# Two seams of a graph layer as pipes of five-tile groups, and TensorE in the gated sum

**Profile.** One profiled execution on the slowest core, in us unless ns is written; L12 is line 12 of the kernel. 1 busy time (PEld: TensorE's weight loads), 2 busy tenths in 40 slices (PEclk: granted clock), 3 DMA queues, 4 the chain that ended last, 5 costly groups with the idle time before them and its releaser, 6 DMA issues. The chain is left out here.

```text
span 3126.6 us, 36327 instructions
## 1 busy us (share of the span) xinstructions
PE 2172.1 (69%) x9660; PEld 1607.1 (51%) x9661; DVE 1695.4 (54%) x4742; ACT 1136.9 (36%) x2965; POOL 2268.6 (73%) x4104
## 2 busy tenths in 40 slices
PE   0383471277776759999999974667778765999940
PEld 0162351144444438788888752444455544777730
DVE  8746898276688863111111255655678884233237
ACT  0121352165555521122222224666656641333310
POOL 3888888588888867888887337886578841888860
PEclk9986555598888868999999986888889985999975
DMA  1110000433333332366666322221112251111111
GB/s 60 21 40 2 6 3 2 190 105 105 105 103 103 103 67 76 114 185 204 186 207 185 114 82 65 53 53 39 36 42 53 53 27 39 20 30 23 28 17 42
DMA packets 173466, 233.41 MB, mean 75 GB/s; under 512 B 59883, under 2 KB 136686, under 8 KB 172270
## 3 DMA queue, kind: packets, MB, share of 16 engines
q0 software_dynamic: 73664, 103.00, 14.9%
q1 hardware_dynamic: 98190, 119.44, 12.2%
q10 hardware_dynamic: 1440, 9.06, 0.7%
HBM read 192.31 MB, written 39.04 MB: 74 GB/s over the span
## 5 line engine op out<-in xcount | busy, mean ns | idle before, releaser
L794 POOL DMA_INDIRECT slots_gnn<-rec_gnn,slot_row_gnn x782 | 767.5, 981 | 213.5 <-issue 140.4
L2129 POOL DMA_INDIRECT arena<-table,slot_gnn x440 | 459.0, 1043 | 201.2 <-issue 78.8
L1156 POOL DMA_INDIRECT rows_gnn<-support,slot_gnn x416 | 402.0, 966 | 100.4 <-issue 59.3
L1201 PE MATMUL banks<-rows_gnn,one_hot 128*128 128x256 f32 x832 | 306.2, 476 | 201.1 <-DMA rows_gnn<-support,slot_gnn 190.7
L1201 PEld LDWEIGHTS banks<-rows_gnn,one_hot 128*128 128x128 f32 x832 | 154.8, 221 | 334.5 <-DMA rows_gnn<-support,slot_gnn 210.1
L2597 POOL DMA_INDIRECT source_rows<-table_g,source_router x256 | 243.6, 952 | 52.0 <-issue 47.6
L772 POOL MEMSET idle<- 128x1 bf16 x2044 | 255.8, 125 | 0.8
L1685 ACT ACTIVATE hidden_private<-banks,b_private 128x256 f32<-128x256 f32 x256 | 121.2, 473 | 353.3 <-PE banks L1653 353.3
L2225 PE MATMUL banks<-weighted,one_hot 128*128 128x260 f32 x880 | 236.5, 416 | 2.7 <-DVE weighted L2319 2.7
L1653 PE MATMUL banks<-slot_xT,w_private 128*128 128x256 f32 x1024 | 228.8, 382 | 1.0 <-DVE slot_xT L1698 1.0
L1663 PE MATMUL banks<-w_private,hidden_private 128*128 128x256 f32 x1024 | 226.3, 379 | 0.0
(11 more groups left out here) (512 smaller groups left out, 3983.7 us busy)
## 6 DMA issues: line engine op xcount, KB each, us to landing
w_private<-in_w1p SPq DMA_DIRECT2D x32, 1024.0 KB
w_private<-in_w2p SPq DMA_DIRECT2D x32, 1024.0 KB
slots_gnn<-rec_gnn,slot_row_gnn POOLq DMA_INDIRECT x782, 2.1
slot_x<-zero_rows ACTq DMA_DIRECT2D x8, 1024.0 KB, 21.3
slot_rows<-slot_x SPq DMA_DIRECT2D x32, 256.0 KB
slot_y<-slot_out SPq DMA_DIRECT2D x32, 256.0 KB, 2.2
arena<-table,slot_gnn POOLq DMA_INDIRECT x440
rows_gnn<-support,slot_gnn POOLq DMA_INDIRECT x416, 2.8
```

The costliest lines, as they stand in the source:

```text
L794: pool.indirect_dma_start(e.slots, bass.IndirectOffsetOnAxis(e.rows[:, j:j + 1], 0), e.rec[:, j, :], None)\
L1156: pool.indirect_dma_start(e.rows_in[:, k, :], None, table, bass.IndirectOffsetOnAxis(row, 0))\
L1201: mm = pe.matmul(bank_of(k // per), hot[:, k, :], e.rows_in[:, row, :], start=k % per == 0, stop=k % per == per - 1)
L2129: pool.indirect_dma_start(c.raw[:, t % RAW_RING, :], None, c.table1, bass.IndirectOffsetOnAxis(row, 0))\
```

**Starting point.**

- time, median of 3 runs: 3123.68 us (3122.09 to 3126.03)
- the profiled execution's own time: 3128.41 us
- its span in the profile: 3126.6 us, mean granted clock 0.832
- busy over the span: PE 69%, DVE 54%, ACT 36%, POOL 73%
- shared expert's last two chunks, TensorE: 1761.86 to about 1835, layers 19.18 and 17.43 us a chunk
- all 25 tiles of norm 2: statistics, rows: 8.26 us, 9.01 us on VectorE
- projection to the messages' table (L1914): 14.6 us of TensorE in 100 matmuls
- TensorE busy, 1880 to 1900 and 2580 to 2600: 0.64 us and 3.96 us of 20
- granted clock, 1880 to 1900, 2580 to 2600, 3060 on: 0.63, 0.50, 0.50
- fetching 50 tiles of expert rows (L1557): 1.25 us apart on GpSimd

**Computes.**

```python
# end of layer 0: shared expert and two routed experts per node
x = x + gelu(n1 @ W1s + b1s) @ W2s + b2s + sum_k gate_k * expert_out[slot_k]     # n1 = layernorm(x)
# layer 1, messages over 50,000 edges
n2 = layernorm(x)
table = [n2 @ Wf.T | scores | n2 @ Wr.T | scores]                                # 136 columns a node
x = x + softmax_weighted_sum(table[src], dst) + linear_attention(n2)
# layer 1, router: a graph attention over 32,768 edges on 16 columns, then 4 experts
n3 = layernorm(x)
h = n3 @ W_gat;  a_src = (h * att_src).sum;  a_dst = (h * att_dst).sum           # the router's table
gates = softmax(top2(layernorm(gat(h, a_src, a_dst))))
x = x + sum_e gates[:, e] * (gelu(n3 @ W1[e] + b1[e]) @ W2[e] + b2[e])           # the gated sum
```

**Patch.** The two norms and the projections behind them leave their own stages. In `shared_rest_stage` the remaining shared expert, norm 2, the turns and the projection to the messages' table run by groups of five tiles in one stage, the table is stored group by group, and the slots of the edges are loaded in this stage. The gather then waits for nothing but the new block. The weights of the linear attention are still asked for in the new block. In `norm3_table_g_stage` the scaling of the sums, norm 3, the turns, the router's projection and its products run by groups; ScalarE makes the normed rows. In `finish_stage` TensorE adds up ten of the 25 tiles as matmuls with a diagonal of gates that ScalarE makes, and VectorE adds each result to `x`. `attend_stage` keeps its work, and some of its buffers move onto room of the edges' records.

```diff
+def shared_rest_stage(c, block, ctx, shared, e1, met_n):
...
+        sp.wait_ge(c.records_placed, 1)
+        sp.dma_start(e1.slot[:].rearrange("p t w -> p (t w)"),
+                     e1.slots[0:P * e1.tiles, :].rearrange("(p t) w -> p (t w)", p=P)).then_inc(e1.slot_in, 16)
+        for g, (lo, hi) in enumerate(groups):
+            sp.wait_ge(kept, hi)
+            sp.dma_start(c.table1[lo * P:hi * P, :].rearrange("(t p) w -> p t w", p=P), rows[:, lo:hi, :]).then_inc(stored, 16)
...
+        def turn(t):
+            pe.wait_ge(normed, t + 1)
+            if t >= 2:
+                pe.wait_ge(copied, t - 1)
+            for h in range(KD):
+                mm = pe.transpose(turn_room(t)[:, h, :], xn[:, t, h * P:(h + 1) * P], c.ident[:])
+            mm.then_inc(turned, 1)
+
+        def project(t):
+            pe.wait_ge(copied, t + 1)
+            if t >= 4:
+                pe.wait_ge(kept, t - 3)
+            for k in range(KD):
+                mm = pe.matmul(table_room(t), c.xT[:, k, t * P:(t + 1) * P], w_all[:, k, :],
+                               start=k == 0, stop=k == KD - 1)
+            mm.then_inc(projected, 1)
+        layer1(0)
+        ...
+        for t in range(CHUNK_TILES):
+            layer2(0, t)
+        layer1(1)
+        pe.wait_ge(w_ready, 1)
+        for t in range(CHUNK_TILES):
+            layer2(1, t)
+            for u in range(per_y * t, per_y * (t + 1)):
+                turn(u)
+                if u >= per_y:
+                    project(u - per_y)
+        for u in range(early, T):
+            turn(u)
+            project(u - per_y)
+        for u in range(T - per_y, T):
+            project(u)
...
+        gelus(0)
+        root(0)
+        gelus(1)
+        root(1)
+        root(2)
+        for u in range(T):
+            if u == early - 2 * per_y:
+                root(3)
+            if u == early:
+                root(4)
+            copy(u)
+            if u >= per_y:
+                keep(u - per_y)
+        for u in range(T - per_y, T):
+            keep(u)
...
+        def variances(g):
+            lo, hi = groups[g]
+            dve.wait_ge(c.ring_used, state[0])
+            for t in range(lo, hi):
+                op = dve.bn_stats(stats[:, t, :], c.X[:, t, :])
+            ch.then(op)
+            for t in range(lo, hi):
+                op = dve.bn_aggr(mv[:, t, :], stats[:, t, :])
+            ch.then(op)
+            dve.tensor_scalar(sd[:, lo:hi], mv[:, lo:hi, 1], 1e-5, None, ALU.add).then_inc(var_ready, 1)
+
+        def normalise(g):
+            lo, hi = groups[g]
+            dve.wait_ge(rooted, g + 1)
+            ch.then(dve.reciprocal(sd[:, lo:hi], sd[:, lo:hi]))
+            for t in range(lo, hi):
+                dve.tensor_scalar(xn[:, t, :], c.X[:, t, :], mv[:, t, 0:1], sd[:, t:t + 1], ALU.subtract, ALU.mult)\
+                   .then_inc(normed, 1)
+
+        dve.wait_ge(biases, 32)
+        half = T * CHOSEN // 2
+        for t in range(CHUNK_TILES):
+            fetched(half // 2 + CHOSEN * t)
+            add(t)
+            if t == 0:
+                dve.wait_ge(folded, 1)
+                dve.wait_ge(loaded, 16 * 5)
+                dve.tensor_copy(w_all[:].rearrange("p k (i m) -> p i k m", i=2)[:, :, :, FEAT:MSG],
+                                fold_room.rearrange("p (i k h) -> p i k h", i=2, k=KD)).then_inc(w_ready, 1)
+            if t == 1:
+                variances(0)
+        normalise(0)
+        variances(1)
+        fetched(CHOSEN * first)
+        variances(2)
+        fetched(half + half // 2)
+        normalise(1)
+        normalise(2)
+        for t in range(CHUNK_TILES):
+            fetched(half + half // 2 + CHOSEN * t)
+            add(CHUNK_TILES + t)
+            if t == 2:
+                variances(3)
+        fetched(T * CHOSEN)
+        variances(4)
+        normalise(3)
+        normalise(4)
...
-        ch.then(dve.tensor_tensor(agg[:, :, 0:FEAT], agg[:, :, 0:FEAT],
-                                  den[:].rearrange("p (g o) -> p g o", o=1).to_broadcast([P, T * HEADS1, FEAT]),
-                                  ALU.mult))
-        x = c.X[:].rearrange("p t (h f) -> p (t h) f", f=FEAT)
-        ch.then(dve.tensor_tensor(x, x, agg[:, :, 0:FEAT], ALU.add))
...
+def norm3_table_g_stage(c, block, ctx, met_n):
...
+        for g, (lo, hi) in enumerate(groups):
+            sp.wait_ge(out, g + 1)
+            sp.dma_start(c.table_g[lo * P:hi * P, :].rearrange("(t p) w -> p t w", p=P), c.tab[:, lo:hi, :]).then_inc(stored, 16)
+        sp.wait_ge(stored, 16 * len(groups))
...
+        def keep(t):
+            act.wait_ge(turned, t + 1)
+            act.copy(c.xT[:, :, t * P:(t + 1) * P], turn_room(t)).then_inc(copied, 1)
+
+        for g, (lo, hi) in enumerate(groups):
+            act.wait_ge(var_ready, g + 1)
+            act.activation(sd[:, lo:hi], sd[:, lo:hi], ACT.Sqrt).then_inc(rooted, 1)
+            act.wait_ge(scaled, g + 1)
+            for t in range(lo, hi):
+                if t >= ring:
+                    act.wait_ge(turned, t - ring + 1)
+                act.activation(xn[:, t % ring, :], c.X[:, t, :], ACT.Identity, scale=sd[:, t:t + 1], bias=shift[:, t:t + 1])\
+                   .then_inc(normed, 1)
+                if t >= 2:
+                    keep(t - 2)
+        keep(T - 2)
+        keep(T - 1)
...
+            pe.wait_ge(normed, t + 1)
+            if t >= ring:
+                pe.wait_ge(copied, t - ring + 1)
+            for h in range(KD):
+                mm = pe.transpose(turn_room(t)[:, h, :], xn[:, t % ring, h * P:(h + 1) * P], c.ident[:])
+            mm.then_inc(turned, 1)
+            if t >= 3:
+                project(t - 3)
+        for t in range(T - 3, T):
+            project(t)
...
+        def rows(g, lo, hi):
+            n = hi - lo
+            agg = c.agg[:, lo:hi, :].rearrange("p t (h f) -> p (t h) f", f=FEAT + 1)[:, :, 0:FEAT]
+            x = c.X[:, lo:hi, :].rearrange("p t (h f) -> p (t h) f", f=FEAT)
+            den = c.den1[:, lo * HEADS1:hi * HEADS1].rearrange("p (g o) -> p g o", o=1).to_broadcast([P, n * HEADS1, FEAT])
+            ch.then(dve.tensor_tensor(agg, agg, den, ALU.mult))
+            ch.then(dve.tensor_tensor(x, x, agg, ALU.add))
+            for t in range(lo, hi):
+                op = dve.bn_stats(stats[:, t, :], c.X[:, t, :])
+            ch.then(op)
+            for t in range(lo, hi):
+                op = dve.bn_aggr(mv[:, t, :], stats[:, t, :])
+            ch.then(op)
+            dve.tensor_scalar(sd[:, lo:hi], mv[:, lo:hi, 1], 1e-5, None, ALU.add).then_inc(var_ready, 1)
+
+        def scales(g, lo, hi):
+            dve.wait_ge(rooted, g + 1)
+            ch.then(dve.reciprocal(sd[:, lo:hi], sd[:, lo:hi]))
+            dve.scalar_tensor_tensor(shift[:, lo:hi], mv[:, lo:hi, 0], -1.0, sd[:, lo:hi], ALU.mult, ALU.mult)\
+               .then_inc(scaled, 1)
+
+        def table(g, lo, hi):
+            shape = [P, hi - lo, HID_G]
+            h = c.tab[:, lo:hi, 0:HID_G]
+            dve.wait_ge(ready, g + 1)
+            dve.tensor_copy(h, table_room(g)).then_inc(taken, 1)
+            dve.wait_ge(taken, g + 1)
+            for i, to in ((0, a_src[:, lo:hi, :]), (1, c.edge_tab[:, lo:hi, 0:NE1])):
+                ch.then(dve.tensor_tensor(prod[:], h, att[:, i:i + 1, :].to_broadcast(shape), ALU.mult))
+                ch.then(dve.tensor_reduce(to, prod[:].rearrange("p t (h e) -> p t h e", e=NE1), AX.X, ALU.add))
+                if i == 0:
+                    dve.sem_inc(out, 1)
+
+        dve.wait_ge(loaded, 48)
+        for g, (lo, hi) in enumerate(groups):
+            rows(g, lo, hi)
+            if g >= 2:
+                table(g - 2, *groups[g - 2])
+            scales(g, lo, hi)
+        for g in range(len(groups) - 2, len(groups)):
+            table(g, *groups[g])
...
+BY_PE = (3, 4)
+ADDED_BEHIND = (3, 7, 10)
...
+        for g, tiles in enumerate(mine):
+            sp.wait_ge(gated, EXPERTS1 * CHUNK_TILES * (g + 1))
+            store(tiles)
+        for n, k in enumerate(BY_PE):
+            sp.wait_ge(added, CHUNK_TILES * (n + 1))
+            store(groups[k])
...
+        for n, t in enumerate(pe_tiles):
+            if n >= 2:
+                act.wait_ge(summed, n - 1)
+            for x in range(EXPERTS1):
+                op = act.activation(diag[:, n % 2, x, :], c.ident[:], ACT.Copy, scale=c.gates1[:, t, x:x + 1])
+            op.then_inc(diag_made, 1)
...
+        for n, t in enumerate(pe_tiles):
+            pe.wait_ge(diag_made, n + 1)
+            if n >= 4:
+                pe.wait_ge(added, n - 3)
+            for x in range(EXPERTS1):
+                mm = pe.matmul(c.bank[:, n % 4, 0:D].rearrange("p (k d) -> p k d", k=KD), diag[:, n % 2, x, :], row(x, t),
+                               start=x == 0, stop=x == EXPERTS1 - 1)
+            mm.then_inc(summed, 1)
...
+        for tiles, upto in zip(mine, ADDED_BEHIND):
             for x in range(EXPERTS1):
                 for t in tiles:
```

(212 more changed lines are left out.)

79 lines of the change are left out of this document (37 added, 42 removed).

**Outcome.** Change in run time: -1.7%.

The changed kernel takes 3071.02 us (3069.28 to 3074.18, 8 runs) where the kernel before takes 3124.04 us in the same comparison (3122.09 to 3127.32, 8 runs): a ratio of 0.983, 95% interval 0.982 to 0.9841, or 53 us (1.7%) less. The profiled execution has a span of 3071.3 us and a mean granted clock of 0.837.

The account below looks back on a forecast made before the run. In three stretches one engine works while the others wait for a whole stage. Savings of 13 us (first seam), 19 us (second seam) and 9.5 us (gated sum) sum to 41.5 us, giving 3082 us, between 3066 and 3100.

Parts of the forecast that it names:

- first seam: From shared expert to first messages folded: gather 20 us earlier, preparation some 19 us instead of 12.7; 13 us saved.
- gated sum: At the kernel's end: VectorE's 39.7 us falls to 28, three stores give back 2 us; 9.5 us saved.
- Second seam: From the sums' scaling to the router's first operation: 72.3 us becomes 53 as a VectorE-bound pipe; 19 us saved.
- counter-case: Sums between the seams: the loop of 55 rounds changes rhythm, 0.8 us more a round gives 3126 us; slower 0.02.

**Why the prediction was right, and where one term was too small.**

The prediction gave 3082 us with a range of 3066 to 3100 us, and 3071.0 us was measured. The direction, the three places and the sizes of two of them held. The first seam gave about twice its forecast, and less than half of that came from the overlap on which the prediction built.

**Main cause.** The 53 us come from three stretches in which one engine had worked while the others waited for a whole stage, and from the waits between those stages. Each part of the change put alone into the kernel before gave its share: the first seam 25.7 us, the second 19.2 us, the gated sum 9.2 us, together 54.1 us. The stretches between hardly moved: the sum over the messages took 668.2 us (667.1 before), and the router with its experts kept 437.0 us.

**First seam, forecast 13 us, measured 25.** This is the step that failed. The forecast was 20 us from an earlier gather less 6.3 us from a longer preparation behind it (13.7, entered as 13). Both pieces erred the same way.

The gather was put at about 1869; it started at 1861.56, 25.6 us earlier than before counted from the stage's first matmul. The prediction gave no sum for its 20 us, so how this miss of 5.6 us divides stays open. The one figure that it gave on this path was too large: about 20 us of turns (the transpose of a tile on TensorE) and projections (its product with the table's weights) between the second chunk's tiles of the shared expert. The trace has the 15 turns and 12 projections there in 9.5 us, at a granted clock of 1.00. Three tiles took 2.05 us between two tiles of the shared expert:

```profile
1822.78 0.38 PE L1834 MATMUL banks<-ident,normed_rows 128*128 128x128 f32 x2
...
1824.83 3.62 PE L1824 MATMUL banks<-w,hidden_rest 128*128 128x256 f32 x16
```

The other piece was the preparation of VectorE between the gather's start and the first messages folded: 19 us were expected in place of 12.7, since 2 MB of weights are asked for only when the block begins. It took 13.3 us. The weights were asked for from 1860.90 on and were in at 1870.08, and VectorE had other preparation to do meanwhile, so it waited only 0.64 us for them.

**What the first seam's gain is made of.** The prediction reasoned mostly from overlap with the shared expert. It was taken away in one run: all statistics, rows, turns and projections stood behind the shared expert again, and everything else of the new stage was kept. That kernel took 3082.3 us. The way from the stage's first matmul to the gather divides like this (us, from the traces):

| | first matmul to the end of VectorE's last addition | from there to the gather | together |
|---|---|---|---|
| kernel before | 74.8 | 52.8 | 127.6 |
| new stage without the overlap | 75.9 | 37.7 | 113.6 |
| changed kernel | 83.6 | 18.3 | 101.9 |

So the overlap costs 7.7 us beside the shared expert and saves 19.4 us behind it, 11.7 us net. The other 14.0 us come without it. These lines of the kernel before show where they lay:

```profile
1833.81 2.84 DVE L1855 SCALAR_TENSOR_TENSOR x<-expert_row_ring,gate_of,x 128x256 f32<-128x256 f32 x5
...
1850.09 9.03 PE L888 MATMUL banks<-ident,xn 128*128 128x128 f32 x50 [17.29 <-DVE xn L871]
...
1863.93 1.86 PE L1906 MATMUL banks<-att,w_nat 64*128 64x4 f32 x8 [4.81 <-DMA att<-in_att_t]
...
1866.06 14.58 PE L1914 MATMUL banks<-w_all,xT 128*128 128x136 f32 x100 [0.27 <-DVE w_all L1930]
...
1880.97 0.38 SPq L1896 DMA_DIRECT2D table<-arena  x1
```

The meeting ahead of the statistics took 1.8 us and is gone. Between the last turn and the first projection 6.9 us passed, since the projection's weights were asked for only after the norm; 1.9 us of that were eight small matmuls on these weights, which now run beside the shared expert. From the last table row kept to the gather it took 8.5 us, and takes 5.2 us where only the last group's store remains. These three make 12.0 us, about 10 of them time that no engine's work filled. The remaining 2.0 us are a net of smaller shifts, above all that rows, turns and projections run as one stream: from the first statistics to the last table row kept it was 42.5 us before and 32.5 us in the run without the overlap. No run took these pieces apart.

**Second seam, forecast 19 us, measured 20.0 in the trace and 19.2 alone.** The forecast was 53 us from the scaling of the sums to the router: 3.8 us for the weights, about 7.2 us for each of five groups and 13 us behind the last. The same stretch, counted from the end of the reciprocal just ahead, took 52.4 us (53.5 with the sum of the weights and the reciprocal). That the total held so closely is partly luck, since its terms erred in opposite directions. The first two groups took only 6.0 us each, because no earlier group's table is taken between them, and the later ones about 7.2 us. About 15 us stood behind the last group, 8 of them VectorE's waits for TensorE, which takes 1.17 us a tile there at a granted clock of 0.50. With one group in place of five the seam took 70.5 us and the kernel 3089.8 us, so the groups carry 17 of the 20 us.

**Gated sum, forecast 9.5 us, measured 9.2.** VectorE's part fell from 39.7 to 28.0 us (3033.58 to 3061.6). The tiles of TensorE were nearly always ready in time, with 0.78 us of wait at the first pass. The stores at the end gave back 2.4 us where 2 were expected: from VectorE's last addition to the end it was 7.3 us before and is 9.7 us now.

**The counter-case** was that the 55 rounds of message sums between the two seams lose 0.8 us each. They lost 1.2 us altogether, 0.02 us a round.

**What to carry to other kernels.**

Between two stages, count what no engine's work fills: the meeting, weights that are asked for only after it, a pipeline that runs dry and fills again, and the receipt of a store that had to wait for the last tile. Here the new stage gave 14.0 us at the first seam without any overlap with the neighbouring work, and about 10 of them were such gaps as the traces show them; the overlap gave 11.7 us. Price a pipe of groups by its slowest engine a group plus the last group's way through all the others, and test it with one group: that run separates the groups from the rest of the change. Price work that moves beside a busy engine at the clock that is granted there: one tile's turn and projection took 0.68 us at 1.00 and 1.33 us at 0.50.

**What the runs showed of the hardware that was not expected.**

TensorE's granted clock stayed at 0.50, the level of 1.2 GHz, through a stretch in which its records show it busy all the time. In the run with one group, the stage of turns (128 columns) and router projections (16 columns) has this row (busy us and instruction counts of PE, PEld, DVE, ACT, POOL, then the granted clock, DMA share and GB/s):

```profile
2580.00:2600.00 20.00, 20.00 (x104) 20.00 (x104) 0.00 (x0) 14.35 (x34) 0.00 (x0) 0.50 0.00 1
```

The kernel before has the same with the router's projections alone: 100 matmuls in a row take 21.5 us, and from 2610 to 2631 TensorE is busy for 21.00 of 21 us at a granted clock of 0.50.

At the first seam, with the same turns but projections of 136 columns, the clock was 1.00 ahead of the wait of 4.79 us, fell to 0.50, and rose again soon after TensorE resumed. The changed kernel's timeline has the projection of one tile at 1.11 us and that of the next at 0.63 us, less than 3 us after the restart:

```profile
1848.11 1.11 PE L1842 MATMUL banks<-w_all,xT 128*128 128x136 f32 x4
1849.02 0.43 PE L1834 MATMUL banks<-ident,normed_rows 128*128 128x128 f32 x2
1849.29 0.63 PE L1842 MATMUL banks<-w_all,xT 128*128 128x136 f32 x4
```

The Trainium skill, "TensorE: Matmul & The Clock Gate", Part 1, says that "the default state is throttled, and activity releases the throttle". The first seam agrees with that: 0.50 from 1846 to 1849, 0.99 from 1849 to 1856. The second seam shows that busy time in the records alone is not enough to tell that the clock will rise. What made the difference was not tried; the two stretches differ in their projections and in how long TensorE had stood before them, 4.79 us at the first seam and 31.5 us in the run with one group.
